# Two feed-forward layers from eight block products to seven (Strassen's 2x2 scheme)

**Profile.** One profiled execution on the slowest core, in us unless ns is written; L12 is line 12 of the kernel. 1 busy time (PEld: TensorE's weight loads), 2 busy tenths in 40 slices (PEclk: granted clock), 3 DMA queues, 4 the chain that ended last, 5 costly groups with the idle time before them and its releaser, 6 DMA issues.

```text
span 3402.6 us, 36868 instructions
## 1 busy us (share of the span) xinstructions
PE 3107.9 (91%) x14228; PEld 2594.4 (76%) x14228; DVE 1690.7 (50%) x2408; ACT 829.1 (24%) x1001; POOL 415.1 (12%) x352
## 2 busy tenths in 40 slices
PE   3666646999999999999999999999999999999998
PEld 2556625888888878888888878888888788888886
DVE  7988747444444444444444544444444444444444
ACT  5667622111111112111111121111111211111110
POOL 6877711000000020000000010000000200000001
PEclk7677677999999999999999999999999999999999
DMA  4453122111111142111111241111111421111113
GB/s 149 149 198 146 77 105 99 50 50 49 49 49 44 43 111 75 50 49 49 49 49 50 57 117 50 49 49 49 49 49 50 112 68 43 48 40 48 49 50 62
DMA packets 114335, 236.55 MB, mean 70 GB/s; under 512 B 7632, under 2 KB 73168, under 8 KB 114256
## 3 DMA queue, kind: packets, MB, share of 16 engines
q1 hardware_dynamic: 104896, 201.37, 17.3%
q0 software_dynamic: 9360, 34.08, 4.5%
HBM read 185.10 MB, written 50.33 MB: 69 GB/s over the span
## 4 chain that ended last, share of the span: by engine, by line
PE 82%; DVE 2%; DMA 2%; POOL 0%; issue 0%; DVEq 0%; ACT 0%; POOLq 0%
PE ps_h L1219 14%; PE ps_h L1220 14%; PE ps_h L1221 14%; PE ps_y L1219 13%; PE ps_y L1220 13%; PE ps_y L1221 13%; DMA x_raw<-z_rows,index 1%; PE ps_x L1212 1%; DVE over L929 0%; POOL out_dram L841 0%; DVE counts L981 0%; DMA h_hi<-z_rows,index 0%; DVE x_lo L929 0%; DVE acc L1100 0%; DVE t L929 0%
## 5 line engine op out<-in xcount | busy, mean ns | idle before, releaser
L1100 DVE SCALAR_TENSOR_TENSOR acc<-ps_y,weight_now,acc 128x512 f32<-128x512 f32 x960 | 720.4, 750 | 1396.7 <-PE ps_y L1221 1391.8
L1219 PE MATMUL ps_h<-x_hi,w_hi 128*128 128x512 f32 x2048 | 797.0, 389 | 4.4 <-DVE w_lo L929 2.6
L1219 PE MATMUL ps_y<-w_hi,h_hi 128*128 128x512 f32 x2048 | 799.7, 390 | 0.0
L1221 PE MATMUL ps_y<-w_hi,h_lo 128*128 128x512 f32 x2048 | 797.3, 389 | 0.0
L1220 PE MATMUL ps_y<-w_lo,h_hi 128*128 128x512 f32 x2048 | 797.3, 389 | 0.0
L1221 PE MATMUL ps_h<-x_hi,w_lo 128*128 128x512 f32 x2048 | 796.7, 389 | 0.0
L1220 PE MATMUL ps_h<-x_lo,w_hi 128*128 128x512 f32 x2048 | 796.7, 389 | 0.0
L895 ACT ACTIVATE h_sb<-ps_h 128x1024 f32<-128x1024 f32 x128 | 131.7, 1029 | 2183.7 <-PE ps_h L1221 2183.7
L1219 PEld LDWEIGHTS ps_h<-x_hi,w_hi 128*128 128x128 f32 x2048 | 384.4, 188 | 84.8 <-issue 3.0
L1221 PEld LDWEIGHTS ps_y<-w_hi,h_lo 128*128 128x128 f32 x2048 | 384.7, 188 | 80.2
L1221 PEld LDWEIGHTS ps_h<-x_hi,w_lo 128*128 128x128 f32 x2048 | 384.4, 188 | 79.9
(11 more groups left out here) (144 smaller groups left out, 1797.7 us busy)
## 6 DMA issues: line engine op xcount, KB each, us to landing
w_raw<-in_L_ffn_W_dram SPq DMA_DIRECT2D x128, 1024.0 KB, 5.2
x_sb<-in_x_dram SPq DMA_DIRECT2D x32, 512.0 KB, 4.9
v_sb<-in_ctx_dram SPq DMA_DIRECT2D x32, 512.0 KB, 9.5
out_dram<-x_sb SPq DMA_DIRECT2D x8, 2048.0 KB, 9.9
z_rows<-z_sb SPq DMA_DIRECT2D x7, 2048.0 KB, 7.6
z_rows<-ek SPq DMA_DIRECT2D x1, 2048.0 KB, 7.2
out_dram<-acc,index POOLq DMA_INDIRECT x32, 6.6
x_raw<-z_rows,index POOLq DMA_INDIRECT x24, 6.4
```

What stands on the lines that cost most here:

```text
L1100: nc.vector.scalar_tensor_tensor(a, ps_y[:, tile % 2], weight_now[:, s:s + 1], a, ALU.mult, ALU.add).then_inc(y_added, 1)
L1219: nc.tensor.matmul(out, lh, rh, start=first, stop=False)
L1221: return nc.tensor.matmul(out, ll, rh, start=False, stop=stop)
```

**Timings so far.**

| what | before |
|---|---|
| median of 3 runs | 3405.89 us (3405.34 to 3410.74) |
| profiled execution, its span | 3404.48 us, 3402.6 us |
| TensorE busy (matmul) | 3107.9 us, 91%, 14228 instructions |
| VectorE busy | 1690.7 us, 50% |
| ScalarE busy | 829.1 us, 24% |
| GpSimd busy | 415.1 us, 12% |
| HBM read, written | 185.10 MB, 50.33 MB |
| chain that ended last | PE 82%, DVE 2%, DMA 2% |

**Reference program.**

```python
x = x + _L0_xattn_ref(8, 512, 1024, ..., _layernorm(x, axis=-1), ctx_2048)   # a scan over tokens
x = x + _L0_ffn_ref(_layernorm(x, axis=-1), Wg, bg, W1, W2)

# _L0_ffn_ref: N = 4096 tokens, D = 1024, E = 4 experts, H = 4096, capacity = 1024
for i in range(E):
    ...
    sel_p, sel_idx = jax.lax.top_k(score, capacity)
    p = jnp.where(jnp.isfinite(sel_p), sel_p, 0.0)[:, None]
    tok = flat_x[sel_idx]                              # 1024 x 1024
    h = jax.nn.gelu(tok @ W1[i], approximate=False)    # 1024 x 4096
    y = h @ W2[i] * p                                  # 1024 x 1024
    out = out.at[sel_idx].add(y)
```

**Patch.** Both layers are computed by Strassen's scheme (in Winograd's form): each pair of 128-row blocks of the hidden layer, and each group of output quadrants, is seven block products of sums in place of eight of the parts. An expert now has two phases. Phase one computes all hidden rows, 16 pairs of blocks; `combine` and Gelu make four quarters, GpSimd makes four sums of them (`hs`), and three of the quarters and the four sums are stored to `h_dram`. Phase two loads them back, 56 half products per expert; GpSimd makes the sums of W2's blocks (`t_sums`), and quadrants of the output are weighted and accumulated per product. Token rows are gathered, summed (VectorE for the first expert, GpSimd for the later ones), stored to `xt_dram`, loaded as 28 blocks per expert (before: 8 tiles of rows) and transposed: for the later experts in six windows of the phase before and at the start of their own. The program is unrolled over experts, pairs and half products.

```diff
-        ps_h = ps("ps_h", [P, 2, CAP])
-        ps_y = ps("ps_y2", [P, 2, HALF])
-        ps_x = ps("ps_x", [P, 2, HALF])
...
+        bank = [ctx.enter_context(nc.psum_tensor(f"bank{i}", [P, HALF], F32)) for i in range(8)]
...
+            def stage(e, t):
+
+                buf = stage_of(e, t)[0]
+                sp.wait_ge(x_sum_done, 4 * (HT * e + t) + 4)
+                sp.dma_start(xt_dram[t, 0:4].rearrange("o p n -> p o n"),
+                             rows[buf][:].rearrange("p r (k n) -> p (r k) n", n=HALF)).then_inc(staged[buf], 16)
+                sp.dma_start(xt_dram[t, 4:7].rearrange("o p n -> p o n"), sums[buf][:]).then_inc(staged[buf], 16)
...
+                sp.dma_start(h_dram[g, 0:3, :, r].rearrange("o p n -> p o n"), hp[:, 0:3]).then_inc(pure_out, 16)
...
+                sp.dma_start(h_dram[g, 3:7, :, r].rearrange("o p n -> p o n"), hs[:]).then_inc(sums_out, 16)
...
+                n = pair_of(e, p)
+                h12, h22, h11, h21 = (hp[:, k] for k in range(4))
...
+                nc.gpsimd.tensor_tensor(hs[:, 0], h21, h22, ALU.add).then_inc(h_sum_done, 1)
+                pool.wait_ge(h_sum_done, 4 * n + 1)
+                nc.gpsimd.tensor_tensor(hs[:, 1], hs[:, 0], h11, ALU.subtract).then_inc(h_sum_done, 1)
+                nc.gpsimd.tensor_tensor(hs[:, 3], h11, h21, ALU.subtract).then_inc(h_sum_done, 1)
+                pool.wait_ge(h_sum_done, 4 * n + 3)
+                nc.gpsimd.tensor_tensor(hs[:, 2], h12, hs[:, 1], ALU.subtract).then_inc(h_sum_done, 1)
...
+            def t_sums(e, g, which):
...
+                out, left, right = ((ta, b12, b11), (tb, b22, ta), (b12, b22, b12), (ta, b21, tb))[which]
...
+                    nc.gpsimd.tensor_tensor(out[:, r], left[:, r], right[:, r], ALU.subtract).then_inc(t_done, 1)
...
+            def split_h(e, ml):
+                dve.wait_ge(h_hi_done, halves_before(e, ml) + 1)
+                hi, lo = h_slot[ml % 4]
+                tt(lo[:], lo[:].bitcast(F32), hi[:].bitcast(F32), ALU.subtract).then_inc(h_lo_done, 1)
+
+            def split_v(e, ml):
+                g, i, q = half_of(ml)
+                dve.wait_ge(v_hi_done, halves_before(e, ml) + 1)
+                hi, lo = v_slot[ml % 3]
+                tt(lo[:], v_source(i)[:, 2 * q:2 * q + 2], hi[:].bitcast(F32), ALU.subtract).then_inc(v_lo_done, 1)
...
+                tt(hp[:, j], bank[4 * (n % 2) + b][:], kept[:, part], ALU.add).then_inc(combined, 1)
...
+                nc.vector.scalar_tensor_tensor(target, bank[(i % 2) * 4 + t][:], weight[:, e, s:s + 1], target,
+                                               ALU.mult, ALU.add).then_inc(y_dve, 1)
...
+            def half(e, ml):
+                g, i, q = half_of(ml)
+                last = half_of(ml - 1)[:2] if ml else None
+                if q == 0 and last:
+                    for t in (2, 3):
+                        evacuate(e, *last, t)
+                    if e + 1 < E and last in WINDOWS:
+                        split_x(e + 1, BUILD[WINDOWS[last]], 3)
+                if ml + 2 < HALVES:
+                    split_h(e, ml + 2)
+                    split_v(e, ml + 2)
+                if q == 1:
+                    if e + 1 < E and (g, i) in WINDOWS:
+                        for t in range(3):
+                            split_x(e + 1, BUILD[WINDOWS[g, i]], t)
+                    for t in (0, 1):
+                        evacuate(e, g, i, t)
...
+                for c in range(QC):
+                    last = product(out[:], [w[:, c] for w in w_ops[k]], [x[:, c] for x in x_ops[k]],
+                                   c == 0 and k in (0, 1, 5), c == QC - 1)
+                last.then_inc(p1_mm, 1)
...
+            def pair(e, p):
+                for k in range(STEPS):
+                    if e == 0 and p == 0:
+                        for kk in ((0, 1), (2,), (3,), (4,), (6,), (5,), ())[k]:
+                            for t in range(HT):
+                                transpose_x(0, kk, t)
+                    hidden(e, p, k)
...
+            def outputs(e, ml):
+                g, i, q = half_of(ml)
+                m = halves_before(e, ml) + 1
+                for done in (h_hi_done, h_lo_done, v_hi_done, v_lo_done):
+                    pe.wait_ge(done, m)
+                for t in range(HT):
+                    out = bank[(i % 2) * 4 + t]
...
+                    for r in range(2):
+                        last = product(out[:], [h[:, r, t * P:(t + 1) * P] for h in h_slot[ml % 4]],
+                                       [v[:, r] for v in v_slot[ml % 3]],
+                                       i in (0, 1, 5) and q == 0 and r == 0, q == 1 and r == 1)
...
             lists(0)
...
+            for e in range(E):
+                for p in range(PAIRS):
+                    pair(e, p)
+                for ml in range(HALVES):
+                    outputs(e, ml)
```

**Forecast.** The prediction took TensorE's number of matmuls to bound the kernel from 552 us to the end. Its terms summed as 3406 - 348 + 30 + 35 + 15 = 3138 us; it expected 3135 us, between 3070 and 3230 us.

**Effect.** Change in run time: -6.6%.

The changed kernel takes 3184.43 us (median of 4 runs, 3177.13 to 3186.64) against 3405.61 us of the kernel before (median of 4 runs); the ratio is 0.9344, with a 95% interval of 0.9326 to 0.9361. The forecast was 3135 us, between 3070 and 3230 us. The profiled execution, of 3177.13 us, is the quickest of the four.

The account below looks back on a forecast made before the run.

Parts of the forecast that it names:

- 348 us leave the path: TensorE from 552 us on: large matmuls fall from 12288 to 10752, and 1536 x 0.2265 us leave the path.
- 448 transposes in place of 256 and waits in windows: +30 us: TensorE: 336 transposes between experts cost about 48 us, waits of 1.5 us in 18 windows 27 more; net +30 us.
- Start: +35 us: First expert's tokens: sums, a store and 28 reloads, three in flight, take 47 us, partly under the first products: +35 us.
- Changes of phase and tail: +15 us: Seven changes of phase and the kernel's tail together add 15 us.
- the other engines fit: Phase two: VectorE needs 3.9 us per half product of 5.44 us, GpSimd's 16 sums 19 us per group of 76 us.
- The strongest way to end slower: GpSimd slows VectorE or operands come late: 224 half products take 7.0, not 5.44 us, +349 us, 3490 us; slower 0.06.

**Why the forecast held, and which of its steps failed.**

The kernel got faster because 1536 of 12288 large matmuls left TensorE, the engine that sets the end, and the others kept their pace: they start every 0.2267 us before and after, at full clock, but for some after stalls (below). The kernel before with 1536 of its matmuls left out, all in the hidden layer, and no other change, took 3060.2 us against 3406.9 us: -347 us, where 1536 x 0.2267 gives 348. Of these the changed kernel keeps 221 us; it stands 3184.4 - 3060.2 = 124 us above that run, with as many large matmuls.

- *348 us leave the path.* Right, by the trace and by the run. VectorE was busy for 43% of the 640 us that the forecast read, with TensorE busy all the time, so the count on TensorE was the thing to count.
- *448 transposes in place of 256 and waits in windows: +30 us.* This step failed. After the first pair of blocks, TensorE lost 40.5 us around transposes before and 40.4 us now. Transposes became more, but before they had stood between output tiles with waits of their own for the gathered rows (17.3 us); in windows in the middle of phase two the waits for reloaded rows are 4.2 us in all, where the forecast put 27 us of waiting, 1.5 us in each of 18 windows.
- *Start: +35 us.* The mechanism was right, the size not: 25.5 us until the first product and 24.3 us within the first pair, 50 us. The forecast put much of the reloads under the first products. In the first pair 11 us of the 24.3 are still waits for reloaded blocks. With the first expert's gather, sums and store left out the first product came 36.4 us earlier and the time fell by 35 us (25 us by the traces), while the loss around the first pair's transposes stayed: the round trip through DRAM and what follows the first product are two costs, one after the other.
- *Changes of phase and tail: +15 us; the other engines fit.* This is the term that was most too small: the losses ahead of phase one's products rose by 49.5 us and the rest by some 22 us, 72 us for 15. The forecast costed VectorE only in phase two, where it fits: half a product there has two splits of about 1.5 us and two accumulations of 0.745 us, 4.5 us in 5.44 us (the forecast had 3.9), and TensorE runs at its pace; GpSimd's 16 sums per group took 28 us of 76 (the forecast had 19). In phase one it is VectorE's place in time that counts: when one `hp`, the sum that frees a PSUM bank, comes late, the next product has no bank. Four stalls of 4 us came from order: a load was issued behind a store that waits for GpSimd, and the split of what it brought stands ahead of `hp` in VectorE's queue. With the load issued first all four are gone and the time is 3163.7 us. Twelve stalls of 1.61 us came from GpSimd's sums of token rows, which ran straight after its sums of activations: with those token sums on 8 columns all twelve are gone and the time is 3166.0 us. Three more stalls of 2.0 us stand in the first pair of each later expert, and three further gaps, 9.3 us, at the building of the later experts' lists.
- *The strongest way to end slower: GpSimd's sums slow VectorE's, so that half a product takes 7.0 us, 3490 us in all.* The mechanism is real, the price was not: half a product stayed at 24 x 0.2267 = 5.44 us. A VectorE instruction of 512 columns with both inputs in SBUF took up to 1.77 us beside GpSimd's sums and 0.69 us without them; but VectorE had time to spare in most places, and what reached TensorE was the 12 x 1.61 = 19 us.

That the time came out within 50 us of the forecast is in part luck: 30 us too many for transposes stand against 15 and 57 us too few for the start and the changes of phase.

The four stalls of 4 us cost more than their waits. After each of them the granted clock was at the lower of TensorE's two levels, 1.2 in place of 2.4 GHz, for 3.4 to 6.8 us, and the large matmuls started every 0.43 us; 35 of them in phase one cost some 7 us so, a part of the 49.5. With the load issued first these stretches are gone from the change of phase as well. The first of them in the changed kernel (from:to, span, busy us and count of TensorE's matmuls, weight loads, VectorE, ScalarE, GpSimd, granted clock, DMA share, GB/s):

```profile
928.00:934.80 6.80, 5.79 (x14) 4.56 (x15) 2.69 (x4) 2.45 (x4) 0.00 (x0) 0.50 0.98 361
```

The Trainium skill, page "SBUF — State Buffer", section "Who interferes with whom", says that a VectorE instruction with two inputs in SBUF contends with GpSimd instructions that read SBUF, and that one with at most one, outside its two-port modes, does not. The trace agrees: the sums and splits of W1's blocks, `w_sum` and `w_lo`, both inputs in SBUF, have means of up to 1513 and 961 ns in place of about 0.69 us. The weighted accumulation of phase two, with one input in PSUM, has 745 ns (750 before), and the 128 of 384 that ran mostly beside a GpSimd sum took 741 ns. `x_lo`, also with one input in PSUM, has 683 ns. Groups of VectorE in the changed kernel, 580 to 3161 us (mean in ns behind the busy time):

```profile
L1645 DVE SCALAR_TENSOR_TENSOR c<-bank,weight,c 128x512 f32<-128x512 f32 x383 | 273.7, 745 | 75.4 <-PE bank L1742 75.1
L1367 DVE TENSOR_TENSOR w_lo<-w_sum,w_hi 128x512 fp32r<-128x512 f32 x253 | 238.7, 961 | 122.8 <-ACT w_hi L1184 122.6
...
L1367 DVE TENSOR_TENSOR w_sum<-raw 128x512 f32<-128x512 f32 x126 | 185.7, 1513 | 19.6 <-DMA raw<-in_L_ffn_W_dram 11.3 <-DVE w_lo L1367 0.5
...
L1367 DVE TENSOR_TENSOR x_lo<-bank,x_hi 128x512 fp32r<-128x512 f32 x106 | 68.2, 683 | 47.4 <-ACT x_hi L1188 47.4
```

Left open: the three stalls of 2.0 us in first pairs and some 16 us inside phase two and in small gaps (4 before), which no run took apart. Of the latter 8.6 us, in four, are a wait at the third half product for `v_lo`, the low part of W2's blocks; it fell to 2.8 us in the run with the earlier load, but that run moved the time of several loads at once.

**What to carry to other kernels.**

When one engine sets the pace of a long stretch, count its instructions first: the saving is their number times the pace read from a window, and here it came within 2 us. Then cost every phase of the new order for the other engines, and not only their sum of busy time: look for the one small instruction that frees a buffer, and for what stands ahead of it in its engine's queue. Work that is put on an idle GpSimd is not free for VectorE where both read SBUF: here a VectorE sum of 512 columns took up to 2.6 times as long (1.77 against 0.69 us) as the same with GpSimd idle. And count with a stall what follows it: here the matmuls behind each stall of 4 us started every 0.43 in place of 0.2267 us for a while.

**What the runs showed that was not expected.**

In the kernel before, leaving out an eighth of the large matmuls evenly took 65 us longer than leaving out as many in the hidden layer alone (3125.0 against 3060.2 us). An output tile of three matmuls lasts 0.68 us, less than the 0.75 us of the accumulation that frees one of two banks; the gaps that follow, in some 140 places, ate a fifth of what was saved. An ablation can bring its own stall, and only the trace tells.

Both engines slow down, but not by the same factor. In phase one GpSimd's sum of 512 columns mostly went from 1.29 us alone to between 1.62 and 1.75 us beside VectorE, and VectorE's mostly from 0.69 us to between 1.63 and 1.77 us, so VectorE, the faster one alone, loses more.
